# A routed gated FFN on one core: two-engine routing preamble, row writes from SyncE, visits of TensorE to later code, and tiles turned by held row blocks

**Trace summary.** How to read it: one execution, slowest core, us unless ns; L and a number is a source line. 1 busy time by engine, 2 the same in 40 slices (tenths; PEclk the granted TensorE clock), 3 DMA queues, 4 the chain that set the end, 5 groups by cost and what they waited for, 6 DMA issues and landing times.

```text
span 225.9 us, 4275 instructions
## 1 busy us (share of the span) xinstructions
PE 207.3 (92%) x1506; PEld 194.9 (86%) x1507; DVE 161.7 (72%) x306; ACT 123.6 (55%) x204; POOL 120.7 (53%) x146
## 2 busy tenths in 40 slices
PE   6989875994699999999999999999999999999991
PEld 3758424994699999999999999999999999999990
DVE  5758936586540699749979987995799569974950
ACT  2456821274711757366857758582867265745620
POOL 5000077870530087717878877887287718710751
PEclk9999978899679999999999999999999999999999
DMA  4997426998185017690889779668817891720011
GB/s 140 356 350 271 201 70 179 261 334 285 51 225 195 0 48 250 157 336 33 263 203 308 229 218 279 134 207 223 277 42 249 209 286 52 239 45 0 25 38 35
DMA packets 31555, 41.25 MB, mean 183 GB/s; under 512 B 3112, under 2 KB 27817, under 8 KB 31402
## 3 DMA queue, kind: packets, MB, share of 16 engines
q1 hardware_dynamic: 26082, 28.32, 38.5%
q0 software_dynamic: 4512, 10.50, 18.8%
q10 hardware_dynamic: 936, 2.17, 2.5%
HBM read 36.78 MB, written 6.03 MB: 189 GB/s over the span
## 4 chain that ended last, share of the span: by engine, by line
PE 73%; DVE 12%; issue 7%; POOL 3%; ACT 2%; DMA 2%; DVEq 0%; ACTq 0%; POOLq 0%
PE y_ps L1015 9%; PE y_ps L1017 9%; PE y_ps L1016 8%; PE g_ps L989 7%; PE g_ps L994 7%; PE g_ps L990 7%; PE a_ps L989 6%; PE a_ps L990 6%; PE a_ps L994 6%; DVE arena L770 3%; DMA xg<-x_rows,g_idx 2%; DVE u_lo L776 2%; POOL xg L359 1%; DVE w_lo L668 1%; PE y_ps L948 1%
## 5 line engine op out<-in xcount | busy, mean ns | idle before, releaser
L376 POOL DMA_INDIRECT out_dram<-y_out,s_idx x30 | 42.7, 1422 | 50.3 <-DVE y_out L797 39.6
L518 ACT ACTIVATE arena<-g_ps,b_t 128x384 f32<-128x384 f32 (+1 forms) x64 | 34.5, 539 | 54.0 <-PE g_ps L994 54.0
L770 DVE SCALAR_TENSOR_TENSOR arena<-a_ps,b_t,arena 128x384 f32<-128x384 f32 (+1 forms) x64 | 36.0, 564 | 37.3 <-PE a_ps L994 33.4
L359 POOL DMA_INDIRECT xg<-x_rows,g_idx x32 | 37.6, 1175 | 41.1 <-DVE g_idx L732 24.8
L1017 PE MATMUL y_ps<-w_hi,u_lo 128*128 128x256 f32 x168 | 48.5, 288 | 1.5 <-issue 1.5
L1015 PE MATMUL y_ps<-w_hi,u_hi 128*128 128x256 f32 x168 | 49.6, 296 | 0.2
L1016 PE MATMUL y_ps<-w_lo,u_hi 128*128 128x256 f32 x168 | 48.6, 289 | 0.0
L367 POOL DMA_INDIRECT y_out<-in_x_dram,g_idx x32 | 37.3, 1165 | 9.8 <-issue 9.8
L662 DVE TENSOR_TENSOR w_lo<-w_raw,w_hi 128x1024 fp32r<-128x1024 f32 x32 | 37.3, 1222 | 5.0 <-DMA xg<-x_rows,g_idx 3.7
L524 ACT ACTIVATE u_hi<-arena 128x384 fp32r<-128x384 f32 (+1 forms) x64 | 30.7, 480 | 16.8 <-DVE arena L770 16.8
L989 PE MATMUL g_ps<-xr_hi,w_hi 128*128 128x256 f32 (+3 forms) x128 | 37.5, 306 | 0.9 <-ACT xr_hi L506 0.7
(11 more groups left out here) (147 smaller groups left out, 301.9 us busy)
## 6 DMA issues: line engine op xcount, KB each, us to landing
w_raw<-in_L_ffn_w_dram SPq DMA_DIRECT2D x48, 512.0 KB, 7.5
arena<-in_x_dram SPq DMA_DIRECT2D x4, 512.0 KB, 5.9
x_rows<-arena ACTq DMA_DIRECT2D x4, 512.0 KB, 2.8
b_all<-in_L_ffn_b_dram SPq DMA_DIRECT2D x1, 1024.0 KB, 7.4
xg<-x_rows,g_idx POOLq DMA_INDIRECT x32, 6.5
y_out<-in_x_dram,g_idx POOLq DMA_INDIRECT x32, 4.4
out_dram<-y_out,s_idx POOLq DMA_INDIRECT x30, 3.4
rb_rows<-in_L_ffn_router_b_dram ACTq DMA_DIRECT2D x4, 0.0 KB
```

The costliest lines, as they stand in the source:

```text
L359: nc.gpsimd.indirect_dma_start(out=xg[:, s * DIM:(s + 1) * DIM], out_offset=None, in_=x_rows, in_offset=bass.IndirectOffsetOnAxis(ap=g_idx ...
L376: nc.gpsimd.indirect_dma_start(out=out_flat, out_offset=bass.IndirectOffsetOnAxis(ap=s_idx[:, i * NSUB + s:i * NSUB + s + 1], axis=0), in_ ...
L770: V.scalar_tensor_tensor(dst, pair[c % RING][0][:, 0:n], b1_t[:, bass.ds(e * (2 * NC) + c, 1)], sig[:, c % SIG_RING, 0:n], ALU.add, ALU.mu ...
```

**Timings so far.**

- median of 3 runs: 227.08 us (226.71 to 228.19)
- profiled execution: 227.65 us, span 225.9 us
- TensorE (PE) busy: 207.3 us (92%)
- VectorE, ScalarE, GpSimd busy: 161.7, 123.6, 120.7 us
- PE busy from 98 to 126 us: 28.00 of 28.00 us
- one gather of a row block on GpSimd (L359), mean of 32: 1175 ns
- first product of tile 0 begins: 37.67 us

**Computes.**

```python
# x: (8, 256, 256) -> 2048 tokens of 256; 8 experts, hidden 1024
q = rotation(x; cond_256, q_right, gate)        # a 256x256 linear map, built from the quaternions
top1 = argmax(softmax(q @ router_w + router_b)) # one expert for each token
for i in range(8):
    a, g = split(q @ w1[i] + b1[i])             # 256 -> 2 x 1024
    y = (a * sigmoid(g)) @ w2[i] + b2[i]        # 1024 -> 256
    out += where(top1 == i, y, 0)
return x + out
```

**Patch.**

- Ranking: the offsets of spare tiles and the one-hot rows q_oh are made on GpSimd, beside VectorE's chain, which loses seven steps and q_oh. Logits come in two parts, and the rotation follows them.
- SyncE issues the writes of x_rows; ScalarE's and VectorE's splits of tile 0's weights move behind the preamble.
- TensorE branches six times from the preamble to a landing (one nop and a branch back) that stands in its later code.
- Turns and splits of x go over the row blocks that the tile holds (2 to 4), not over all four.
- Zero products (still32, fp32, 512 columns) run before and between tile 0's turns.
- The constant SPLIT_C, equal to NC, is written out; that alters no instruction.

```diff
 @ sync
+            for b in range(1, NB // 2, 2):
+                sp.wait_ge(x_rot_done, b + 1)
+                sp.dma_start(x_rows_v[:, 2 * b - 2:2 * b + 2, :], x_rot[:, 2 * b - 2:2 * b + 2, :])\
+                    .then_inc(x_rows_written, 16)
 @ gpsimd
+            pool.wait_ge(cnt_ready, 1)
+            for m in range(SPARE):
+                last = G.tensor_single_scalar(over[:, m * NE:(m + 1) * NE], cnt, float((m + 1) * ITEM), ALU.is_gt)
...
+            pool.wait_ge(rank_ready, 1)
...
+            for n in range(NB):
+                G.tensor_scalar(q_oh[:, n * TS:(n + 1) * TS], iota16[:, 0:TS], q_from[:, n:n + 1], None, ALU.is_equal)\
+                    .then_inc(q_oh_ready, 1)
 @ scalar, vector
-            def split_x(i):
+            def split_x(i, n):
...
-                    nc.scalar.activation(xr_hi[:, k * ITEM:(k + 1) * ITEM], xk_ps[k][:, :], ACT.Copy)\
+                    nc.scalar.activation(xr_hi[:, k * ITEM:k * ITEM + n], xk_ps[k][:, 0:n], ACT.Copy)\
 @ vector
-            link(V.tensor_reduce(til, over, AX.X, ALU.add))
-            link(V.tensor_tensor_scan(spare_end, ones[:, 0:NE], til, 0.0, ALU.mult, ALU.add))
-            link(V.tensor_tensor(spare_from, spare_end, til, ALU.subtract))
-            link(V.scalar_tensor_tensor(delta, spare_from, float(ITEM), spare_at[:, :], ALU.mult, ALU.add))
...
-            link(V.tensor_tensor(pos[:, :], pos[:, :], ahead[:, :], ALU.add))
...
-            V.tensor_tensor(q_oh[:, :].rearrange("p (n q) -> p n q", n=NB),
...
 @ tensor
+            def keep_warm_long(out, times):
+                for _ in range(times):
+                    T.matmul(out[:, :], still32[:, 0:P], still32[:, :], start=True, stop=True)
+            def visit(line):
+                visited_from[line] = nc.cur_bb
+                pe.br(f"landing{line}")
+                nc.switch_bb(f"back{line}", parent=visited_from[line])
+            def landing(line):
+                here = nc.cur_bb
+                pe.br(f"past{line}")
+                nc.switch_bb(f"landing{line}", parent=visited_from[line])
+                pe.nop()
+                pe.br(f"back{line}")
+                nc.switch_bb(f"past{line}", parent=here)
...
+            visit(4)
             pe.wait_ge(wr_ready, 1)
...
+            visit(5)
...
             pe.wait_ge(in_row_ready, 1)
...
+            landing(1)
+            visit(6)
             pe.wait_ge(b1_t_done, 1)
-            pe.wait_ge(q_oh_ready, 1)
+            keep_warm(late_ps, 3)
             for n in range(NB):
+                pe.wait_ge(q_oh_ready, n + 1)
                 pe.wait_ge(slots_ready, n + 1)
...
+                if n < NB - 2:
+                    keep_warm(late_ps, 1)
             last.then_inc(idx_summed, 1)
-            keep_warm(late_ps, 16)
+            pe.wait_ge(still32_set, 1)
+            keep_warm_long(late_ps, 5)
...
+            def turn_first(word, i16):
...
+                        for s in range(blocks - 1):
+                            turn((s,), i16, end=False)
+                            keep_warm_long(late_ps, (1, 2, 0)[s])
+                        turn((blocks - 1,), i16)
...
             def by_size(word, low, high, body):
                 if low == high:
                     body(low)
+                    if low in LANDINGS:          # (1, 2, 3, 4)
+                        landing(LANDINGS.index(low) + 3)
...
+                    with pe.If(((i - 1) & 15) >= NE - 1):
+                        turn_first(word, at16)
+                        landing(2)
...
-                        turn(next16)
-                    second_product(word, at1, at2, at16)
+                        turn_held(after, next16)
+                    second_product(word, at1)
```

More of the change, by code:

```diff
@@ L52, in adaln_moe_ffn_kernel @@
     YB = 3
+    LANDINGS = (1, 2, 3, 4)
+    CONSTS = 9
     BANK = (0, 1, 1, 0)
@@ L78, in adaln_moe_ffn_kernel @@
         w1_lo = sb("w1_lo", W1U * UNIT, F32R)
-        w2_hi = sb("w2_hi", max(SPLIT_COLS, 1), F32R)
-        w2_lo = sb("w2_lo", max(SPLIT_COLS, 1), F32R)
+        w2_hi = sb("w2_hi", W2U * UNIT, F32R)
+        w2_lo = sb("w2_lo", W2U * UNIT, F32R)
         arena = sb("arena", NB * DIM)
@@ L142, in adaln_moe_ffn_kernel @@
         still = sb("still", ITEM, BF16)
+        still32 = sb("still32", ITEM)
         mx = sb("mx", NB)
@@ L151, in adaln_moe_ffn_kernel @@
         slot_r = sb("slot_r", NB, I32)
-        q16 = sb("q16", NB, BF16)
+        q_f = sb("q_f", NB)
+        q_from = sb("q_from", NB)
+        past = sb("past", NB)
+        moved = sb("moved", NB)
+        over = sb("over", NE * SPARE)
+        sums = [sb(f"sums{b}", 4 + NE) for b in range(3)]
+        of_token = sb("of_token", NB * NE)
         r_f = sb("r_f", NB)
         idx_f = sb("idx_f", TAB * NSUB)
+        cnt, base, spare_from, delta = (sm[:, a * NE:(a + 1) * NE] for a in range(4))
+        til = sums[0][:, 4:4 + NE]
+        spare_end = sums[1][:, 4:4 + NE]
         def part(a, at, cols):
@@ L159, in adaln_moe_ffn_kernel @@
         TS = TAB * NSUB
-        eq, cum, pos, ahead = (part(work, a * NB * NE, NB * NE) for a in range(4))
+        eq, cum, pos = (part(work, a * NB * NE, NB * NE) for a in range(3))
         slot_oh = part(work, 4 * NB * NE, NB * P // 2).bitcast(F16).rearrange("p (n r) -> p n r", n=NB)
@@ L179, in adaln_moe_ffn_kernel @@
         still_set = sem("still_set")
+        still32_set = sem("still32_set")
         b2_loaded = sem("b2_loaded")
@@ L202, in adaln_moe_ffn_kernel @@
         ranks_ready = sem("ranks_ready")
+        cnt_ready = sem("cnt_ready")
+        rank_ready = sem("rank_ready")
+        spare_ready = sem("spare_ready")
         slots_ready = sem("slots_ready")
@@ L225, in adaln_moe_ffn_kernel @@
         u_hi_done = sem("u_hi_done")
-        u_lo_done = [sem(f"u_lo_done{c}") for c in range(SPLIT_C)]
+        u_lo_done = [sem(f"u_lo_done{c}") for c in range(NC)]
         mm2_done = sem("mm2_done")
@@ L295, in load_tile @@
                 for h in range(W2U):
[L296 to L299, removed]
+                    sp.wait_ge(w2_split, i)
                     load_w2(e, h)
@@ L347, in _ @@
                                     base=-1, pattern=[[1, P]], channel_multiplier=-1).then_inc(consts_ready, 1)
-            nc.gpsimd.iota(spare_at[:, :], pattern=[[-ITEM, NE]], base=(NE - 1) * ITEM, channel_multiplier=0,
+            nc.gpsimd.iota(spare_at[:, :], pattern=[[-1, NE]], base=NE - 1, channel_multiplier=0,
                            allow_small_or_imprecise_dtypes=True).then_inc(consts_ready, 1)
+            for a in range(3):
+                last = nc.gpsimd.memset(sums[a][:, :], 0.0)
+            last.then_inc(consts_ready, 1)
             for m, size in enumerate(SIZES[:-1]):
@@ L354, in _, with link @@
             row_bound = pool.to_reg(TOK - 1)
+            links = [5]
+            def link(ins):
+                links[0] += 1
+                ins.then_inc(pool_chain, 1)
+                pool.wait_ge(pool_chain, links[0])
+            G = nc.gpsimd
+            of_token_en = of_token[:, :].rearrange("p (e n) -> p e n", n=NB)
+            pool.wait_ge(consts_ready, CONSTS)
+            pool.wait_ge(cnt_ready, 1)
+            for m in range(SPARE):
+                last = G.tensor_single_scalar(over[:, m * NE:(m + 1) * NE], cnt, float((m + 1) * ITEM), ALU.is_gt)
+            link(last)
+            link(G.tensor_tensor(til, over[:, 0:NE], over[:, NE:2 * NE], ALU.add))
+            link(G.tensor_tensor(til, til, over[:, 2 * NE:3 * NE], ALU.add))
+            G.tensor_tensor(spare_from, spare_at[:, :], til, ALU.subtract)
+            for step, (a, b) in zip((1, 2, 4), ((0, 1), (1, 2), (2, 1))):
+                link(G.tensor_tensor(sums[b][:, 4:4 + NE], sums[a][:, 4:4 + NE], sums[a][:, 4 - step:4 + NE - step], ALU.add))
+            pool.sem_inc(spare_ready, 1)
+            link(G.tensor_tensor(delta, spare_end, spare_from, ALU.add))
+            link(G.tensor_tensor(of_token_en, oh[:, :].rearrange("p (e n) -> p e n", n=NB),
+                                 delta.unsqueeze(2).to_broadcast([P, NE, NB]), ALU.mult))
+            for half in (4 * NB, 2 * NB):
+                link(G.tensor_tensor(of_token[:, 0:half], of_token[:, 0:half], of_token[:, half:2 * half], ALU.add))
+            link(G.tensor_tensor(moved[:, :], of_token[:, 0:NB], of_token[:, NB:2 * NB], ALU.add))
+            pool.wait_ge(rank_ready, 1)
+            G.tensor_tensor(q_from[:, :], q_f[:, :], e_from[:, :], ALU.add)
+            link(G.tensor_scalar(past[:, :], q_f[:, :], float(NSUB), float(NSUB), ALU.is_ge, ALU.mult))
+            link(G.tensor_tensor(past[:, :], past[:, :], moved[:, :], ALU.mult))
+            link(G.tensor_tensor(q_from[:, :], q_from[:, :], past[:, :], ALU.add))
+            for n in range(NB):
+                G.tensor_scalar(q_oh[:, n * TS:(n + 1) * TS], iota16[:, 0:TS], q_from[:, n:n + 1], None, ALU.is_equal)\
+                    .then_inc(q_oh_ready, 1)
             def gather(i):
@@ L362, in gather, with wait_gathered @@
```

(183 more changed lines are left out.)

80 lines of the change are left out of this document (27 added, 53 removed).

**Estimate beforehand.** TensorE bounds the kernel from about 71 us; before that the preamble's chain, tile 0's gather and two TensorE stops set the end. Sum: 227.1 - 5.0 - 3.5 - 1.2 - 2.4 - 1.5 + 2.5 = 216.0 us, range 210 to 223.

**Effect.** Slower: a run takes 5.2% more time than it did.

The changed kernel takes 240.15 us (237.88 to 241.69, 10 runs) where the kernel before took 228.03 us (226.71 to 229.05, 10 runs): ratio 1.052, 95% interval 1.048 to 1.056. It is slower by about 12 us. The profiled execution took 241.62 us, at the slow end of these runs, so its span of 239.9 us, 14.0 us more than before, overstates the 12 us of the medians.

What follows compares the result with a forecast made beforehand.

Steps and rivals of the forecast that it cites:

- The visits fetch that code earlier: minus 5.0 us: Tile 0: TensorE's "issue" stops of 3.51 and 1.54 us, read as code met first, go as visits fetch it: minus 5.0 us.
- Visits on the path: plus 2.5 us: Preamble: each visit may stop TensorE 1.5 to 3.5 us; those ahead of logits and ranks partly on the path: plus 2.5 us.
- The clock, "minus 3.5 us": Tile 0's two stretches: without stops and with zeros, two thirds of 3.4 plus 1.8 us come back: minus 3.5 us.
- The ranking chain, minus 1.5 us: Preamble: VectorE loses 1.5 us of steps and q_oh's 0.89 us to GpSimd, which may end later: minus 1.5 us.
- Turns by held blocks, minus 2.4 us: Off tile 0: about ten blocks fewer, two turns each at 0.12 us of saturated TensorE: minus 2.4 us.
- One gather less, minus 1.2 us: Tile 0: holding three blocks, its turn no longer waits for the fourth gather, one issue of 1.18 us: minus 1.2 us.
- The way in which I said the time might end slower: Visited code does not stay, most of the 5.0 and 3.5 us remain, six visits cost 2 us each: about 231 us.

**Why the prediction was wrong.**

The forecast was 216 us, 11 us faster; measured was 240.15 us against 228.03, 12 us slower, outside the range. The main cause is the visits, the branches of TensorE to its later code and straight back: with them taken out of the changed kernel, the ratio to the kernel before falls from 1.052 to 1.0097 (231.17 us), and put alone into the kernel before, they make it 1.0429 (238.56 us). The second cause is the routing chain on GpSimd: with VectorE in its place, and no visits, the ratio is 0.9942 (227.98 us). Point by point:

- **"The visits fetch that code earlier: minus 5.0 us" failed.** I read two stops of TensorE in tile 0 (3.51 and 1.54 us, held by nothing in the data) as fetches of code. That was right: a 16 KB code fetch runs from 54.19 to 55.31 us, inside the first, and one from 57.33 to 58.51 us, across the start of the second. But I took it that code once visited would be at hand later. With the visits PE stops 4.20 us ahead of tile 0's first product, 4.40 us ahead of the next tile's turn and 1.55 us ahead of the one after that; without them 3.69, 4.20 and 1.29 us. There are 15 code fetches with the visits and 9 without, and from tile 0's first product on there are seven in both, so the visits saved none. Why not is open: the visited block may have been dropped, or may not be the one that was wanted. The second stop was also no jump past unused copies, as I had it, but stands in a straight run, between two products of one group:

```profile
58.02 0.38 PE L1016 MATMUL y_ps<-w_lo,u_hi 128*128 128x256 f32 x1
59.94 0.37 PE L1017 MATMUL y_ps<-w_hi,u_lo 128*128 128x256 f32 x1 [1.54 <-issue]
```

- **"Visits on the path: plus 2.5 us" was a cost of 9.6 us.** I priced a visit as one stop of 1.5 to 3.5 us, partly hidden. The one between the turns of x, right ahead of the router's product, stops TensorE for 5.86 us. With that visit alone in the kernel the stop is 5.35 us and the ratio 1.0483, 3.9 of the 4.2 points that all six cost. So one badly placed visit is nearly the whole cost of the visits, since the router's product waits right behind it, and all of the preamble behind that. Only one fetch, of 1.15 us, lies in the 5.35 us; 2.4 us pass ahead of it and 1.8 us behind it. The Trainium skill ("Runtime: NRT & Kernel Launch", section "Instruction fetch mechanics") says that code comes in 16 KiB blocks, that it is fetched ahead only in sequence, and that a taken branch to a block not at hand waits for a DMA; the trace agrees, with 16 KB packets, and with one in, or across the start of, each of tile 0's stops at a far jump. The prediction had not reckoned with it.
- **The clock, "minus 3.5 us", gave nothing, and went the other way first.** I took back two thirds of what the clock lacked in tile 0, 5.2 us in two stretches. Since the stops stayed, the same two stretches lack 5.1 us after the change. And behind the new stop in the preamble, from 14 to 24 us, the granted clock is 0.53 (its lower level, 1.2 GHz) where it was 1.00 before and is 1.00 without visits: two sets of four turns of x took 0.95 and 0.85 us behind the stop, where the two sets just ahead of it took 0.45 and 0.48. The lists of row indices are 8.9 us later with the visits: the router's product begins 6.25 us later, and 2.8 us more are lost up to VectorE's first step on the logits, where 48 products took 2.79 us instead of 1.52. No run changed the clock by itself.
- **"The ranking chain, minus 1.5 us" was plus 3.5 us.** I noted that GpSimd's many small linked steps might end later, and still booked a gain. They took 6.0 us from the counts to q_oh's first row (27.92 to 33.90 us), and the 16 rows of q_oh took 5.84 us, where VectorE made all of q_oh in one operation of 0.89 us. Lists were ready at 31.1 us with GpSimd and at 27.2 us with VectorE, both without visits.
- **A stop that I had not seen in the diff: about 4 us ahead of tile 0's first product.** The change moves tile 0's turn in front of the branch that picks the copy by tile width. Before, that branch came first, and the fetch behind it (32.69 to 33.78 us) lay in the wait for the gathers, which ended at 36.52 us; now the fetch begins after the turn. With the turn put back behind the branch (no visits, ranking on VectorE) the stop is gone and the first product begins at 37.09 instead of 40.38 us. The whole took 227.01 us, no different from 227.98 us by the ratios (0.9952 and 0.9942): the next stop grew from 4.26 to 5.78 us, and why it did is open.
- **"Turns by held blocks, minus 2.4 us" was of about the right size.** The turns leave out the row blocks that a tile does not hold. From tile 2's first product to the end takes 128.6 us where it took 130.3, 1.7 us less; no run had this part alone. It does not show in the sum because the new stop of 1.55 us in tile 1 gives it back.
- **"One gather less, minus 1.2 us" was oversized.** Tile 0 holds three blocks, so its turn no longer waits for the fourth gather. From the lists to the landing of the last gather waited for takes 8.57 us where it took 8.95, so it gave about 0.4 us. With the turn behind the branch, lists to first product takes 9.6 us (27.5 to 37.09) where it took 10.1; zeros among the turns were changed along with it.

The way in which I said the time might end slower, code that does not stay and visits that cost 2 us each, was nearest to what came, with a chance of 0.07. Its 231 us were too low even by its own terms, which add up to 232 to 234 us (227.1 less 1.2, 2.4 and 1.5, plus 12 for the six, with less than half of the clock's 3.5 taken back), and 2 us a visit was too little: one alone cost 3.9 points, about 8.8 us.

**What to carry to other kernels.**

When an engine stops on "issue" at a jump into code it has not run, count the fetches of its instruction queue, and look at which jump each follows and whether it lies inside the stop, before trying to warm that code: here a visit was itself a stop of 4.3 to 5.9 us, and the code was fetched again when it was wanted as often as without visits. What hid such a fetch was an order of the program in which the branch comes ahead of a wait that is there anyway, though the run that put this order back gained nothing in all; whoever moves a wait across a branch should look for this. And a chain split over two engines ends with the slower of them: price the helper's steps one by one, from its own small operations.

**What the runs showed of the hardware.**

- At a far jump of TensorE in tile 0 (to a copy of the first product, or past the copies to the next turn) the stops were 2.9 to 5.8 us in these kernels, with one fetch of 16 KB of 0.9 to 1.3 us in them or across their start; a jump there and straight back in the preamble cost 4.3 to 5.9 us, also with one whole fetch inside.
- Small operations on GpSimd took 0.2 to 0.4 us each: 0.21 us on 8 columns and 0.40 on 128, so sixteen times the columns took twice as long. The groups of the kernel after on POOL from 27 to 40 us (busy, mean ns, idle before):

```profile
L407 POOL TENSOR_SCALAR q_oh<-iota,q_from 128x44 f16<-128x44 bf16 x16 | 5.8, 391 | 0.1
...
L393 POOL TENSOR_TENSOR sums<-sums 128x8 f32<-128x8 f32 x3 | 0.6, 210 | 0.2
...
L396 POOL TENSOR_TENSOR of_token<-oh,sm 128x128 f32<-128x128 bf16 x1 | 0.4, 401 | 0.1
```

- Code does stay for a while: in the kernel before, the last 16 KB code fetch begins at 61.0 us of 225.9, although tiles 1 to 7 go round three of the six copies of the first product (256, 288 and 352 columns).
